# Attention halves start one place earlier in an eigenvalue recurrence, and sign passes move by a slot

## The diff under test

The list of halves begins with three empty halves instead of five. Signs and counts of a middle block belong to the slot that `slot_of_block` gives instead of the one after. ScalarE takes those of a pass's last block where all were taken before and those of the middle blocks at the slot's end, behind the next layer norm. PE counts the middle blocks after the next transposes and value matmuls instead of ahead of them. The separate semaphore `pl_ready` for VectorE's products is merged into `pr_ready`.

```diff
 def half_list():
-    halves = [("none", 0)] * 5
+    halves = [("none", 0)] * 3

 def products(n):
-    return sum(len(CUTS[i // NB]) - 1 for i in range(n + 1) if i % NB < NB - 1)
+    return sum(2 if i % NB == NB - 1 else len(CUTS[i // NB]) - 1 for i in range(n + 1))

-    BLOCKS_AFTER.setdefault(slot_of_block(_n) + (_n % NB < NB - 1), []).append(_n)
+    BLOCKS_AFTER.setdefault(slot_of_block(_n), []).append(_n)

-            def signs(S):
+            def signs(S, ends_a_pass):
                 for n in BLOCKS_AFTER.get(S, []):
+                    if (n % NB == NB - 1) != ends_a_pass:
+                        continue
...
-                    if b == NB - 1:
-                        e.wait_ge(pl_ready, 2 * (ps + 1))
-                    else:
-                        e.wait_ge(pr_ready, products(n))
+                    e.wait_ge(pr_ready, products(n))
...
-                signs(S)
+                signs(S, True)
                 if after:
...
                 if S in ROOTS_AFTER:
                     root(ROOTS_AFTER[S])
+                signs(S, False)
...
                     i.then_inc(q_s, 1)
-                sums(S, False)
                 if S == HIST_IN:
...
                 if nx and not nx.gat:
                     each(bk[0], part(t[1]), whole(wvo)).then_inc(q_v, 1)
+                sums(S, False)
...
-                            e.wait_ge(pl_ready, 2 * ps)
...
-  TT(v4(prodL, KB, f)[:, 0:KB - 1], ..., ALU.mult).then_inc(pl_ready, 1)
+  TT(v4(prodL, KB, f)[:, 0:KB - 1], ..., ALU.mult).then_inc(pr_ready, 1)
...
-  TT(v4(prodL, KB, f)[:, KB - 1, 1], ..., ALU.mult).then_inc(pl_ready, 1)
+  TT(v4(prodL, KB, f)[:, KB - 1, 1], ..., ALU.mult).then_inc(pr_ready, 1)
```

More of the change, by code:

```diff
@@ L360, in build @@
         td_in, td_rep, wy_ps, wy_dv, wy_ac, lull = sems("td_in td_rep wy_ps wy_dv wy_ac lull")
-        m_ready, dl_ready, p_done, pr_ready, pl_ready, sgn_ready, sum_ps, hist_in, hist_ps = sems(
-            "m_ready dl_ready p_done pr_ready pl_ready sgn_ready sum_ps hist_in hist_ps")
+        m_ready, dl_ready, p_done, pr_ready, sgn_ready, sum_ps, hist_in, hist_ps = sems(
+            "m_ready dl_ready p_done pr_ready sgn_ready sum_ps hist_in hist_ps")
         lam_rdy, lam_ps, nrm_in, nrm_rt, z_rdy, z_ps, y_rdy, u_ps, u_sb = sems("lam_rdy lam_ps nrm_in nrm_rt z_rdy z_ps y_rdy u_ps u_sb")
@@ L1255, in _ @@
                     if b == NB - 1:
-                        TT(v4(prodL, KB, f)[:, 0:KB - 1], pb[:, 1:KB], pb[:, 2:KB + 1], ALU.mult).then_inc(pl_ready, 1)
+                        TT(v4(prodL, KB, f)[:, 0:KB - 1], pb[:, 1:KB], pb[:, 2:KB + 1], ALU.mult).then_inc(pr_ready, 1)
                         rec.note(TT(v4(prodL, KB, f)[:, KB - 1, 0], pb[:, KB, 0], pb[:, KB + 1, 0], ALU.mult))
@@ L1279, in _ @@
                         rec(STT(uu[0][:, 0:f], uu[0][:, 0:f], ne2p[:, P // 2:P // 2 + 1], uu[1][:, 0:f], ALU.mult, ALU.add))
-                        TT(v4(prodL, KB, f)[:, KB - 1, 1], uu[0][:, 0:f], tt[:, 0:f], ALU.mult).then_inc(pl_ready, 1)
+                        TT(v4(prodL, KB, f)[:, KB - 1, 1], uu[0][:, 0:f], tt[:, 0:f], ALU.mult).then_inc(pr_ready, 1)
                 for _i in range(2):
```

## What the kernel has to compute

```python
h = relu(layernorm(x)); x = x + L0(h, adj)   # two graph convolutions, then LSTMs over windows of 1 to 4 nodes
h = relu(layernorm(x)); x = x + L1(h, adj)   # graph attention: leaky relu of s1[i] + s2[j], masked, softmax
h = relu(layernorm(x)); x = x + L2(h, adj)   # softmax(q k^T / sqrt(C) + adj, causal) v Wo
h = relu(layernorm(x)); x = x + L3(h, adj)   # graph Fourier layer:
# _, U = eigh(normalised Laplacian of adj);  out = U relu((U^T h) W1 + b1) W2 + ...
```

## Baseline

| what | before |
|---|---|
| time, three runs | 883.8, 888.5, 889.63 us (median 888.5) |
| profiled execution: time, span | 889.63 us, 887.9 us |
| granted PE clock over the span | 0.963 |
| busy: PE, DVE, ACT, POOL | 780.5, 712.4, 501.2, 172.9 us |
| DVE busy in 600:640 / 680:740 / 760:800 us | 37.6 of 40 / 58.3 of 60 / 26.0 of 40 us |
| ACT busy in 600:640 / 680:740 / 760:800 us | 35.6 of 40 / 43.5 of 60 / 34.6 of 40 us |
| DVE idle in 752:830 us until a result of PE / ACT / POOL | 12.2 / 4.8 / 0 us |

### Profiler output for the unedited kernel

The page is one execution under the profiler, slowest core; times in us unless marked ns, Lnnn a source line. Parts: engine busy times, 40 slices in busy tenths (PEclk is TensorE's granted clock), DMA queues, the critical chain, the costliest instruction groups (busy, mean ns, idle before and its releaser), DMA issues.

```text
span 887.9 us, 13699 instructions
## 1 busy us (share of the span) xinstructions
PE 780.5 (88%) x3731; PEld 522.3 (59%) x3738; DVE 712.4 (80%) x3420; ACT 501.2 (56%) x1106; POOL 172.9 (19%) x398
## 2 busy tenths in 40 slices
PE   3569998999999999999999997579967875988998
PEld 2448885445454566666555554457756654766665
DVE  6876776998888778888888887979989999759433
ACT  0017995665444435444444442268975875788675
POOL 3111111222122112211211210023122420440000
PEclk9999999999999989999999999779998988999999
DMA  9100000000000000000000000000000000000122
GB/s 274 47 1 1 1 2 0 1 1 0 1 0 1 1 0 1 1 1 1 1 1 0 1 1 0 1 1 1 1 0 1 1 1 1 1 1 1 48 72 72
DMA packets 13970, 12.16 MB, mean 14 GB/s; under 512 B 1091, under 2 KB 10822, under 8 KB 13894
## 3 DMA queue, kind: packets, MB, share of 16 engines
q1 hardware_dynamic: 10704, 8.46, 3.3%
q10 hardware_dynamic: 3190, 2.84, 1.1%
HBM read 7.10 MB, written 4.19 MB: 13 GB/s over the span
## 4 chain that ended last, share of the span: by engine, by line
PE 53%; DVE 36%; ACT 5%; issue 5%; POOL 1%; DVEq 0%; ACTq 0%; POOLq 0%
PE bank L663 51%; DVE stat L916 4%; DVE HT L908 3%; DVE VI L910 3%; DVE tt L908 2%; DVE A L909 2%; DVE X L909 2%; DVE T L908 2%; DVE uu L908 2%; ACT T L610 1%; DVE XI L909 1%; PE bank L673 1%; ACT T L522 1%; DVE X L908 1%; ACT T L526 1%
## 5 line engine op out<-in xcount | busy, mean ns | idle before, releaser
L566 ACT ACTIVATE G<-bank,bias 128x512 f32<-128x512 f32 (+1 forms) x252 | 159.0, 634 | 184.2 <-PE bank L663 161.0
L663 PE MATMUL bank<-HT,wih 128*128 128x512 f32 (+1 forms) x504 | 248.9, 581 | 0.4 <-ACT HT L552 0.4
L433 POOL TENSOR_TENSOR col_root<-sa,neg_half 128x1 f32<-128x1 f32 x126 | 69.0, 548 | 425.1 <-DVE sa L910 425.1
L663 PE MATMUL bank<-H,whh 128*128 128x512 f32 (+1 forms) x288 | 135.6, 553 | 1.2 <-DVE H L908 0.6
L522 ACT ACTIVATE T<-X,nbias,rstd 128x128 f32<-128x128 f32 x256 | 104.4, 484 | 4.9 <-DVE nbias L909 4.9
L526 ACT COPY T<-bank 128x512 f32<-128x512 f32 x128 | 74.8, 585 | 51.2 <-PE bank L663 38.9
L663 PEld LDWEIGHTS bank<-VI 128*128 128x128 f32 x254 | 47.5, 202 | 73.1 <-DVE VI L908 46.2
L663 PEld LDWEIGHTS bank<-HT,wih 128*128 128x128 f32 x504 | 80.4, 194 | 10.0 <-issue 3.9
L663 PEld LDWEIGHTS bank<-XI,A 128*128 128x128 f32 x252 | 45.6, 203 | 59.4 <-DVE A L909 50.2
L673 PE MATMUL bank<-ident,T 128*128 128x128 f32 x256 | 41.1, 290 | 40.0 <-ACT T L610 32.3
L909 DVE SCALAR_TENSOR_TENSOR XI<-xy,bank 128x2 f32<-128x2 f32 x125 | 28.2, 225 | 58.8 <-PE bank L663 52.7
(11 more groups left out here) (349 smaller groups left out, 1668.2 us busy)
## 6 DMA issues: line engine op xcount, KB each, us to landing
out_x<-T SPq DMA_DIRECT2D x16, 256.0 KB, 2.3
wih<-in_WihT ACTq DMA_DIRECT2D x1, 1024.0 KB
whh<-in_WhhT ACTq DMA_DIRECT2D x1, 1024.0 KB
qkvT<-in_WqkvT ACTq DMA_DIRECT2D x1, 192.0 KB
wg<-in_Wg ACTq DMA_DIRECT2D x2, 64.0 KB
l3w<-in_L3W ACTq DMA_DIRECT2D x2, 64.0 KB
adjT<-in_adjT ACTq DMA_DIRECT2D x1, 64.0 KB
adj<-in_adj SPq DMA_DIRECT2D x1, 64.0 KB, 2.1
```

The costliest lines, as they stand in the source:

```text
L433: e.tensor_tensor(out=col["root"][:, :], in0=sa[:, 0:1], in1=neg_half[:, :], op=ALU.pow).then_inc(root_ready, 1)
L566: e.activation(G[x.h][:, gate, 0:n], gate_bank(k)[:, 0:n], ACT.Tanh if gate == 2 else ACT.Sigmoid, bias=bias[:, 4 * (x.p - 1) + gate:4 * ( ...
L663: mm = lambda out, l, r, start=True, stop=True: e.matmul(out, l, r, start=start, stop=stop)
```

## On the chip

The kernel now needs 0.79% more time.

| | before | after |
|---|---|---|
| median of 11 runs each | 884.68 us (880.49 to 889.65) | 891.27 us (888.36 to 896.19) |
| ratio, 95% interval | | 1.0079 (1.0054 to 1.0104) |
| profiled execution: time, span | 889.63, 887.9 us | 895.78, 894.1 us |
| granted PE clock over the span | 0.963 | 0.964 |
| busy: PE, DVE, ACT, POOL | 780.5, 712.4, 501.2, 172.9 us | 777.2, 708.4, 501.8, 173.6 us |

A forecast was written before the change was run, and what follows sets the result against it. It took VectorE's eigenvalue-counting recurrence, the lead-in and the tail (paced by PE and ScalarE) as what matters. Lead-in, moved group and tail gave -1.1 us, sign passes +6, transposes -1: about +4 on 888.5, so 892 us, range 884 to 901.

The forecast's parts named there:

- The step of about 4 us: Whole kernel: the forecast's sum of -1.1, +6 and -1 us, about +4 us on 888.5 us.
- the wait at the lead-in: Where the first attention group comes up: VectorE waits about 3.2 us more for the first Prelu, perhaps half made up.
- the split of the sign passes over the two passes of the recurrence: Recurrence: three second-pass blocks can lose 1 to 3 us each, about 6 us; in the first pass little changes.
- a gain of 1 us: PE: issuing the next transposes ahead of the count matmuls gives back perhaps 1 us.
- The sign passes cost about 6 us in the second pass and little in the first.: ScalarE: a middle block's sign pass, now ahead of the next exponentials, delays them; about +6 us.
- The example: Second pass: ScalarE waits for the product ending at 740.2 us, so exponentials start at about 742.1, 2.8 us later.
- Moving one group into the recurrence costs 2.8 us and gives 5.5 in the tail.: One more group is 2.8 us of VectorE work in the recurrence; the tail, at 5.46 us per group, loses one.
- GpSimd's chain in the tail does not bite.: Tail: GpSimd's product chain has some 9 us of slack and should not bite.

## Afterwards

### Why the prediction was right in its time, and where its steps failed

The change made the kernel 0.8% slower: 891.27 us against 884.68, ratio 1.0079 (1.0054 to 1.0104). The forecast was 892 us, out of a sum of about +4 us on 888.5. That the total came so near is luck: the 888.5 us were the middle of three runs, and over eleven runs the kernel before has a median of 884.68. The step of about 4 us became 6.6 us by the medians and 8.2 us between the marks of the traces (first memset of the recurrence to the reciprocal ahead of L3). The direction and the main cause were right; two steps were wrong, the wait at the lead-in and the split of the sign passes over the two passes of the recurrence, and a gain of 1 us was not seen.

**The main cause is that ScalarE is asked for signs before GpSimd's products are ready.** The change asks for a middle block's signs one slot earlier. ScalarE then has nothing to read yet: it waits 8.4 us in all ahead of six sign passes, never before the change. Behind the wait and the sign pass stand the next group's exponentials, then PE's transposes and matmuls, then VectorE, which carries both the recurrence and the attention. With this part of the change alone the kernel took 892.40 us against 883.76 (ratio 1.0074, 1.0045 to 1.0103). Two runs tell the two edits in it apart. With sign passes and counts at the new place inside a slot, but in the slots of before, the ratio was 1.0005 (0.9975 to 1.0035) and no such wait was left. With the old place inside the slot and the earlier slots, the waits grew to 24.9 us and the ratio to 1.0195 (1.0121 to 1.0269). So the earlier slot costs, and the place inside it costs nothing that could be measured. (The merged semaphore was not run alone; the second of these runs keeps both semaphores and loses more.) The waits are a sign of the loss and not its size, since ScalarE would have stood idle for part of them: at the longest, 5.07 us, the exponentials behind it were held up by 2.86 us, about 1.0 us of waiting for the product and 1.8 us of sign pass. The smaller cause is the shorter list of halves: by itself it took 888.41 us against 883.76 (ratio 1.0041, 1.0013 to 1.0070); it is smaller in the medians and the traces, while the two intervals overlap. The Trainium skill, Trainium Architecture — The Big Picture, "Inside one NeuronCore", says that every engine has an instruction stream of its own and that the streams meet only in semaphores. The traces agree: at the longest wait, with this part of the change alone, the product ended at 742.58 us and the sign pass began at 742.68, and the exponentials, whose row maximum was ready at 741.64, began behind it at 744.50.

Step by step:

- *The sign passes cost about 6 us in the second pass and little in the first.* The total was nearly right: 5.7 us between the marks with this part alone (6.5 us by the ratio). The example was right in size: the next exponentials were forecast to start 2.8 us later, and moved from 0.62 to 3.45 us behind the start of the product, which is 2.8 us. The split failed: with this part alone the first pass lost 2.9 us and the second 2.7, so that the total came out near only because the two errors met. The step "in the first pass product and exponentials meet, so little changes" looked at one product that ended as the exponentials began. In the changed kernel ScalarE waited 1.2, 0.4 and 1.9 us there as well. In the second pass the example did not stand for all three blocks: ScalarE waited 2.8, 0.9 and 5.1 us ahead of them, and VectorE lost 2.7 us in all.
- *Issuing the next transposes ahead of the count matmuls gives back perhaps 1 us.* Not seen: with the new place inside the old slots the ratio was 1.0005, between 0.25% less and 0.35% more. A gain of 1 us, 0.11%, lies inside that interval and can be neither shown nor ruled out.
- *The wait at the lead-in grows by 3.2 us, and half of it is made up.* This step failed, and it is the larger part of what the list of halves costs. The first Prelu was awaited 5.67 us instead of 0.93, so 4.7 us more. The interval between two places holds more than six steps of 0.53 us: in it stands one operation that takes 1.07 us beside GpSimd's table instead of 0.22, told below. That makes 4.0 us; the rest is a Prelu that ended 0.7 us later after the first memset than before, in an execution whose granted clock was 0.74 there instead of 0.99. And nothing was made up: with the halves one place earlier and no group moved, the wait was 4.07 us longer, the first pass 4.35 us longer, and the time 890.48 us against 883.76 (ratio 1.0064, 1.0041 to 1.0087). VectorE had little slack to make it up with: it was busy for 37.6 of 40 us in 600:640 us before the change.
- *Moving one group into the recurrence costs 2.8 us and gives 5.5 in the tail.* Right on balance in the traces: against the run just told, moving the group made the first pass 4.5 us longer, the second 1.1 us shorter and the tail 6.7 us shorter; between before and after the tail is 5.4 us shorter. The first pass paid more than 2.8 us, and the likely reason is that its end shifted by a slot as well: VectorE waited 3.06 us for the counts there, 0.49 us with no group moved. ScalarE had the statistics' square root, with two table loads of 1.28 us, and the exponentials of one more group ahead of the last block's signs. The Trainium skill, ScalarE: Activation LUTs, "What ACT_TABLE_LOAD costs", has about 1283 ns for such a load; the trace agrees, with 1.28 us each.
- *GpSimd's chain in the tail does not bite.* Right: VectorE had no wait for GpSimd in the tail after the change. The 9 us of slack themselves were not measured.

Both parts together gave 8.2 us between the marks of the trace, the list alone 2.5, the signs alone 5.7, and 2.5 and 5.7 are 8.2. But each is one trace, and the two with one part only end on a wait for a root that is 1.3 and 1.5 us longer than in the trace with both; without it they would give 5.3 us. In the timed runs they add less well: 1.0041 and 1.0074 against 1.0079 for both. The intervals (to 1.0070, to 1.0103 and to 1.0104) leave room for either, and how much the two parts overlap stays open.

### What to carry to other kernels

Where an engine serves two chains of work in one stream, ask of each instruction not only what it costs but when its input is ready: placed one slot too early it holds up everything behind it. Here six sign passes of 1.06 or 1.91 us cost nothing that could be measured in one slot (ratio 1.0005) and, placed the same way in the slot before, 0.7% of the kernel's time. A stage that begins by waiting gives that wait back only if it has slack later, and here VectorE, busy for 37.6 of 40 us, gave back none of 4.07 us. Measure such parts one by one, since losses can hide a gain beside them: the tail did become 5.4 us shorter. And take the base of a forecast from more than three runs where they spread over almost 6 us, as they did here.

### What the runs showed of the hardware

A VectorE operation of two SBUF inputs that began just behind a GpSimd operation took as long as that one: 1.07 us instead of its usual 0.22. In the timeline of the kernel before:

```profile
583.41 1.08 POOL L447 TENSOR_TENSOR G<-M,d 128x512 f32<-128x512 f32 x1 [2.94 <-DVE HT L908]
...
583.50 1.07 DVE L908 TENSOR_TENSOR uu<-HT,n 128x64 f32<-128x64 f32 x1
```

The Trainium skill, SBUF — State Buffer, "SBUF: two separate sides", has VectorE and GpSimd share a port pair under an exclusive lock held for a whole instruction, which also holds for VectorE operations of two SBUF inputs against GpSimd operations that read SBUF. The rows agree: the short operation ends 0.08 us after the long one (584.57 against 584.49). One that began in the midst of a GpSimd operation, in the second pass, ended 0.15 us after it (690.04 against 689.89) and took 0.60 us instead of 0.29. In the two passes ten such operations took over 0.5 us each, 10.3 us in total. So the busy time of VectorE in the recurrence contains waiting for GpSimd that the waits view cannot list, and the number of steps times their usual duration was too small an estimate of the time between two places. In the changed kernel VectorE had already stopped when GpSimd made the second table of the recurrence, and so did not meet it.
